# The reciprocal multiply and the layer norm scales handed to GpSimd in a fused attention and feed-forward layer

**Profile.** The page is one execution under the profiler, slowest core; times in us unless marked ns, Lnnn a source line. Parts: engine busy times, 40 slices in busy tenths (PEclk is TensorE's granted clock), DMA queues, the critical chain, the costliest instruction groups (busy, mean ns, idle before and its releaser), DMA issues.

```text
span 2279.9 us, 39602 instructions
## 1 busy us (share of the span) xinstructions
PE 2124.2 (93%) x13084; PEld 1093.3 (48%) x13084; DVE 2067.4 (91%) x3982; ACT 1645.7 (72%) x3137; POOL 1391.3 (61%) x1184
## 2 busy tenths in 40 slices
PE   4999999999999999999999999999999999999995
PEld 3445444445454455444445444444545444545443
DVE  5899999999999999999999999999999999999862
ACT  2477777777777777777777777777777777777662
POOL 5347766666766666776566676566676566576334
PEclk8799999999999999999999999999999999999987
DMA  6544445544355554444564444554435555444410
GB/s 150 110 107 103 104 91 130 129 111 103 95 106 113 129 128 101 103 98 98 128 131 106 102 100 91 129 129 115 98 96 106 113 129 123 102 103 93 89 29 24
DMA packets 133466, 242.09 MB, mean 106 GB/s; under 512 B 24848, under 2 KB 79760, under 8 KB 120976
## 3 DMA queue, kind: packets, MB, share of 16 engines
q1 hardware_dynamic: 133264, 239.56, 46.7%
HBM read 136.71 MB, written 83.89 MB: 97 GB/s over the span
## 4 chain that ended last, share of the span: by engine, by line
PE 42%; DVE 32%; issue 10%; SPq 4%; POOL 4%; ACT 4%; DMA 3%; DVEq 0%; POOLq 0%; ACTq 0%
PE d_ps L955 17%; DVE mx L694 17%; PE st_ps L893 12%; PE pv_ps L925 8%; POOL f_lo L465 4%; PE s_ps L911 3%; DVE sums L718 3%; SPq L318 2%; DVE ve L759 2%; PE d_ps L949 2%; SPq L329 2%; ACT probs L653 2%; DVE stats L748 2%; DVE attn L730 2%; DMA q_st<-mparts 1%
## 5 line engine op out<-in xcount | busy, mean ns | idle before, releaser
L653 ACT ACTIVATE probs<-st_ps 128x512 f32<-128x512 f32 x2048 | 1154.8, 597 | 505.2 <-PE st_ps L893 483.6
L694 DVE TENSOR_REDUCE mx<-s_ps 128x1 f32<-128x512 f32 x2048 | 1324.4, 676 | 117.4 <-PE s_ps L911 114.1
L893 PE MATMUL st_ps<-q_st,k_st 50*128 50x512 f32 x2048 | 804.4, 459 | 45.7 <-ACT probs L653 29.8
L911 PE MATMUL s_ps<-k_st,q_st 48*128 48x512 f32 x2048 | 815.8, 464 | 30.8 <-DVE mx L694 20.8
L893 PEld LDWEIGHTS st_ps<-q_st,k_st 50*128 50x128 f32 x2048 | 324.1, 186 | 664.3 <-ACT probs L653 450.5
L925 PE MATMUL pv_ps<-probs,v_ext 128*32 128x512 f32 x4096 | 549.7, 609 | 0.2 <-DVE sums L718 0.2
L473 POOL TENSOR_TENSOR rs<-ve,mhalf 128x2 f32<-128x2 f32 x128 | 90.3, 706 | 444.7 <-DVE mean L760 444.7
L911 PEld LDWEIGHTS s_ps<-k_st,q_st 48*128 48x128 f32 x2048 | 327.2, 186 | 61.7 <-DVE mx L694 50.8
L465 POOL TENSOR_TENSOR f_lo<-yn,f_hi 128x512 fp32r<-128x512 f32 x128 | 175.2, 1379 | 107.8 <-ACT f_hi L618 107.8
L435 POOL TENSOR_TENSOR parts<-parts 128x1024 fp32r<-128x1024 f32 x62 | 148.1, 2389 | 60.4 <-ACT parts L583 60.4
L723 DVE TENSOR_TENSOR sums<-sums,inv 128x256 f32<-128x256 f32 x128 | 164.0, 1281 | 4.4
(11 more groups left out here) (116 smaller groups left out, 3959.4 us busy)
## 6 DMA issues: line engine op xcount, KB each, us to landing
parts_scratch<-parts SPq DMA_DIRECT2D x64, 1024.0 KB, 4.5
q_st<-parts_scratch SPq DMA_DIRECT2D x128, 256.0 KB, 5.5
k_st<-parts_scratch SPq DMA_DIRECT2D x128, 256.0 KB, 6.6
xn<-in_L_attn_x_dram SPq DMA_DIRECT2D x32, 512.0 KB, 9.2
q_st<-parts_scratch SPq DMA_DIRECT2D x128, 128.0 KB, 7.0
k_st<-parts_scratch SPq DMA_DIRECT2D x128, 128.0 KB, 7.4
attnT<-attn SPq DMA_DIRECT2D x512, 32.0 KB, 2.0
y<-in_L_attn_x_dram SPq DMA_DIRECT2D x32, 512.0 KB, 6.5
```

The lines of the kernel that those rows point to most:

```text
L653: nc.scalar.activation(probs[:, u % SLOTS, j, :], st_ps[:, n % 2, :], ACT.Exp, scale=float(D) ** -0.5).then_inc(exp_done, 1)
L694: nc.vector.tensor_reduce(mx[:, col:col + 1], s_ps[:, ring_bank(n), :], AX.X, ALU.max).then_inc(max_done, 1)
L893: nc.tensor.matmul(st_ps[:, n % 2, :], k_st[par][row:row + SROWS + MROWS, slot, c * P:(c + 1) * P], q_st[par][row:row + SROWS + MROWS, slo ...
L911: nc.tensor.matmul(s_ps[:, ring_bank(n), :], q_st[at][row:row + SROWS, slot, qc * P:(qc + 1) * P], k_st[at][row:row + SROWS, slot, :], sta ...
```

**Old kernel.**

- median of 3 runs: 2280.6 us (2273.85 to 2281.94)
- the profiled execution: 2281.66 us, its span 2279.9 us
- TensorE (PE), busy: 2124.2 us, 93% of the span, 13084 matmuls
- VectorE (DVE), busy: 2067.4 us, 91%
- ScalarE (ACT), busy: 1645.7 us, 72%
- GpSimd (POOL), busy: 1391.3 us, 61%
- chain that ended last: PE 42%, DVE 32%, issue 10%, POOL 4%, ACT 4%
- granted TensorE clock, mean: 0.979

**Computes.**

```python
def _layernorm(x, axis=-1, eps=1e-05):
    m = jnp.mean(x, axis=axis, keepdims=True)
    v = jnp.var(x, axis=axis, keepdims=True)
    return (x - m) / jnp.sqrt(v + eps)
...
        q = rope(x @ Wq.T)
        k = rope(x @ Wk.T)
        v = x @ Wv.T
...
        dot = jnp.einsum('bhqd,bhkd->bhqk', q, k) / jnp.sqrt(jnp.float32(s))
        att = jax.nn.softmax(dot, axis=-1)
        out = jnp.einsum('bhqk,bhkd->bhqd', att, v)
        out = out.transpose(0, 2, 1, 3).reshape(b, t, h * s)
        return out @ Wu.T + bu
...
            xr = mu_r * x + (1.0 - mu_r) * x_prev
            xk = mu_k * x + (1.0 - mu_k) * x_prev
            r = jax.nn.sigmoid(jnp.einsum('btc,dc->btd', xr, W_r))
            k = jnp.einsum('btc,dc->btd', xk, W_k)
            k_act = jnp.square(jax.nn.relu(k))
            out = r * jnp.einsum('btc,dc->btd', k_act, W_v)
...
    x = x + _L0_attn_ref(_layernorm(x, axis=-1), L0_attn_Wq, L0_attn_Wk, L0_attn_Wv, L0_attn_Wu, L0_attn_bu)
    x = x + _L0_ffn_ref(_layernorm(x, axis=-1), L0_ffn_W_r, L0_ffn_W_k, L0_ffn_W_v, L0_ffn_mu_r, L0_ffn_mu_k)
```

**Change tried.** GpSimd multiplies by the reciprocals (`divide`), at four places of its list, and the reciprocal alone stays in stage 1 on VectorE. GpSimd also adds epsilon and changes the sign of the mean, straight from the mean and variance, in `scales`; the tiles between (`ve`, `mean`) go. GpSimd's differences of the token shift stand ahead of the sums of the rotary embedding, and VectorE's pieces stand at other places of its table: stage 1 follows stage 0 at once or one row maximum later, stage 2 comes at other places, and the residual, the statistics and the shifts move by one to three places.

```diff
 
-                def scales(s, n, stat, scale, ve, mean, rs, nm):
+                def scales(s, n, stat, scale, used, mv, rs, nm):
 
                     if s.active():
                         a, z = 2 * n, 2 * n + 2
-                        pool.wait_ge(stat, s.count(6, 3 * n + 3))
-                        nc.gpsimd.tensor_tensor(rs[:, a:z], ve[:, a:z], mhalf[:, :], ALU.pow).then_inc(scale, 1)
-                        pool.wait_ge(scale, s.count(4, 2 * n + 1))
-                        nc.gpsimd.tensor_tensor(nm[:, a:z], mean[:, a:z], rs[:, a:z], ALU.mult).then_inc(scale, 1)
+                        pool.wait_ge(stat, s.count(4, 2 * n + 2))
+                        if s.plus(-1).has(4, 2 * n + 2):
+                            pool.wait_ge(used, s.plus(-1).count(4, 2 * n + 2))
+                        nc.gpsimd.tensor_scalar(rs[:, a:z], mv[:, a:z, 1], EPS, None, ALU.add)
+                        nc.gpsimd.tensor_scalar(nm[:, a:z], mv[:, a:z, 0], -1.0, None, ALU.mult).then_inc(scale, 1)
+                        pool.wait_ge(scale, s.count(6, 3 * n + 1))
+                        nc.gpsimd.tensor_tensor(rs[:, a:z], rs[:, a:z], mhalf[:, :], ALU.pow).then_inc(scale, 1)
+                        pool.wait_ge(scale, s.count(6, 3 * n + 2))
+                        nc.gpsimd.tensor_tensor(nm[:, a:z], nm[:, a:z], rs[:, a:z], ALU.mult).then_inc(scale, 1)
+
+                def divide(s, g):
+                    if s.active():
+                        blocks = sums[:, :].rearrange("p (k r) -> p k r", r=32)
+                        pool.wait_ge(norm_step, s.count(3 * NG, 3 * g + 2))
+                        nc.gpsimd.tensor_tensor(blocks[:, :, 0:D], blocks[:, :, 0:D],
+                                                inv[:, :].rearrange("p (k r) -> p k r", r=1)
+                                                .to_broadcast([P, T // 32, D]), ALU.mult).then_inc(norm_step, 1)
...
                 finish(0)
+                divide(b.plus(-1), 3)
                 low_parts(b.plus(1), 1)
                 finish(1)
                 low_a(0)
                 add_bu()
                 low_a(1)
+                divide(b, 0)
                 for n in range(2):
-                    scales(b.plus(-1), n, ln2_stat, ln2_scale, ve2, mean2, rs2, nm2)
+                    scales(b.plus(-1), n, ln2_stat, ln2_scale, yn_done, mv2, rs2, nm2)
 
                 rope_mults(b.plus(2), 0, 0)
                 rope_mults(b.plus(2), 0, 1)
-                rope_sums(b.plus(2), 0)
                 difference(0)
                 difference(1)
+                rope_sums(b.plus(2), 0)
+                divide(b, 1)
                 low_f(0, 0)
                 low_f(0, 1)
                 low_r(0)
-                scales(b.plus(3), 0, ln1_stat, ln1_scale, ve1, mean1, rs1, nm1)
+                scales(b.plus(3), 0, ln1_stat, ln1_scale, xn_done, mv1, rs1, nm1)
                 low_r(1)
                 square(0)
                 low_parts(b.plus(2), 0)
                 square(1)
                 low_f(1, 0)
+                divide(b, 2)
                 low_f(1, 1)
                 rope_mults(b.plus(2), 1, 0)
                 rope_mults(b.plus(2), 1, 1)
                 rope_sums(b.plus(2), 1)
-                scales(b.plus(3), 1, ln1_stat, ln1_scale, ve1, mean1, rs1, nm1)
+                scales(b.plus(3), 1, ln1_stat, ln1_scale, xn_done, mv1, rs1, nm1)
...
-                        act.wait_ge(ln2_scale, s.count(4, 2 * n + 2))
+                        act.wait_ge(ln2_scale, s.count(6, 3 * n + 3))
...
                     elif stage == 1:
                         dve.wait_ge(norm_step, s.count(3 * NG, 3 * g + 1))
                         nc.vector.reciprocal(inv[:, :], blocks[:, :, D]).then_inc(norm_step, 1)
-                        dve.wait_ge(norm_step, s.count(3 * NG, 3 * g + 2))
-                        nc.vector.tensor_tensor(blocks[:, :, 0:D], blocks[:, :, 0:D],
-                                                inv[:, :].rearrange("p (k r) -> p k r", r=1)
-                                                .to_broadcast([P, T // 32, D]), ALU.mult).then_inc(norm_step, 1)
...
-                def layer_stats(s, n, stage, done, src, stats, mv, ve, nm, used):
-
-                    a, z = 2 * n, 2 * n + 2
-                    chunks, per, k = range(a, z), 6, 3 * n
+                def layer_stats(s, n, stage, done, src, stats, mv, used):
+
+                    chunks, per, k = range(2 * n, 2 * n + 2), 4, 2 * n
                     if stage == 0:
                         for c in chunks:
                             ins = nc.vector.bn_stats(stats[:, c, :], src[:, c, :])
                         ins.then_inc(done, 1)
                         return
                     dve.wait_ge(done, s.count(per, k + 1))
-                    dve.sem_inc(dve_passed, 1)
+                    if s.plus(-1).has(6, 3 * n + 3):
+                        dve.wait_ge(used, s.plus(-1).count(6, 3 * n + 3))
                     for c in chunks:
                         ins = nc.vector.bn_aggr(mv[:, c, :], stats[:, c, :])
                     ins.then_inc(done, 1)
-                    dve.wait_ge(done, s.count(per, k + 2))
-                    if s.plus(-1).has(4, 4):
-                        dve.wait_ge(used, s.plus(-1).count(4, 4))
-                    nc.vector.tensor_scalar(ve[:, a:z], mv[:, a:z, 1], EPS, None, ALU.add)
-                    nc.vector.tensor_scalar(nm[:, a:z], mv[:, a:z, 0], -1.0, None, ALU.mult).then_inc(done, 1)
...
                 extras = {(0, 0): [(gate_v, b.plus(-2), 0)], (0, 3): [(gate_v, b.plus(-2), 1)],
-                          (1, 0): [(normalise, prev, 3, 0)], (1, 1): [(normalise, prev, 3, 1)],
+                          (1, 0): [(normalise, prev, 3, 0), (normalise, prev, 3, 1)],
                           (1, 3): [(normalise, prev, 3, 2), (split_max, b, 1, 0)], (2, 0): [(split_max, b, 1, 1)],
                           (3, 3): [(split_xnT, 0)], (4, 0): [(split_xnT, 1)], (4, 3): [(residual, 0)],
-                          (5, 0): [(normalise, b, 0, 0), (stats2_of, 0, 0)], (5, 1): [(stats2_of, 0, 1)], (5, 3): [(residual, 1), (split_max, b, 2, 0)],
-                          (6, 0): [(split_max, b, 2, 1)],
-                          (6, 2): [(stats2_of, 1, 0)], (6, 3): [(stats2_of, 1, 1)],
-                          (7, 1): [(normalise, b, 0, 1)],
-                          (7, 3): [(normalise, b, 0, 2)],
-                          (8, 3): [(stats1_of, 0, 0)], (9, 0): [(normalise, b, 1, 0)], (9, 1): [(stats1_of, 0, 1)],
-                          (9, 2): [(split_max, b, 3, 0)], (9, 3): [(split_max, b, 3, 1), (shift, 1, 0)],
-                          (10, 0): [(shift, 1, 1)],
-                          (10, 3): [(shift, 0, 0)], (11, 2): [(shift, 0, 1)],
-                          (12, 1): [(normalise, b, 1, 1)],
-                          (12, 3): [(normalise, b, 1, 2)],
-                          (13, 0): [(normalise, b, 2, 0)], (13, 2): [(split_max, nxt, 0, 0)], (13, 3): [(split_max, nxt, 0, 1)],
-                          (14, 1): [(stats1_of, 1, 0)], (14, 3): [(stats1_of, 1, 1)],
-                          (15, 1): [(normalise, b, 2, 1)],
-                          (15, 3): [(normalise, b, 2, 2)]}
+                          (5, 0): [(normalise, b, 0, 0), (stats2_of, 0, 0)], (5, 1): [(stats2_of, 0, 1), (normalise, b, 0, 1)],
+                          (5, 2): [(residual, 1)], (5, 3): [(split_max, b, 2, 0)], (6, 0): [(split_max, b, 2, 1)],
+                          (6, 1): [(stats2_of, 1, 0)], (6, 2): [(stats2_of, 1, 1)],
+                          (7, 1): [(normalise, b, 0, 2)],
+                          (8, 0): [(stats1_of, 0, 0)], (8, 1): [(stats1_of, 0, 1)],
+                          (9, 0): [(normalise, b, 1, 0)], (9, 1): [(normalise, b, 1, 1)],
+                          (9, 2): [(split_max, b, 3, 0), (shift, 1, 0)], (9, 3): [(split_max, b, 3, 1), (shift, 1, 1)],
+                          (10, 2): [(shift, 0, 0)], (11, 1): [(shift, 0, 1)],
+                          (12, 0): [(normalise, b, 1, 2)],
+                          (13, 0): [(normalise, b, 2, 0)], (13, 1): [(normalise, b, 2, 1)],
+                          (13, 2): [(split_max, nxt, 0, 0)], (13, 3): [(split_max, nxt, 0, 1)],
+                          (14, 1): [(stats1_of, 1, 0)], (14, 2): [(stats1_of, 1, 1)],
+                          (15, 1): [(normalise, b, 2, 2)]}
```

More of the change, by code:

```diff
@@ L111, in layer_kernel @@
         nm1 = sb("nm1", [P, TC])
-        ve1 = sb("ve1", [P, TC])
-        mean1 = sb("mean1", [P, TC])
         rope_t = sb("rope_t", [P, 2, T])
@@ L132, in layer_kernel @@
         nm2 = sb("nm2", [P, TC])
-        ve2 = sb("ve2", [P, TC])
-        mean2 = sb("mean2", [P, TC])
         mixT = yn[:, :, :].rearrange("p (o c) d -> p o (c d)", o=CB)
@@ L556, in norm1 @@
                     if s.active():
-                        act.wait_ge(ln1_scale, s.count(4, 2 * (c // 2) + 2))
+                        act.wait_ge(ln1_scale, s.count(6, 3 * (c // 2) + 3))
```

(6 more changed lines are left out.)

**After the run.** The edit hardly moved the run time (-0.32%).

The kernel after the change takes 2273.79 us, the median of 20 runs (2265.06 to 2283.96); the kernel before takes 2279.64 us over 20 runs. The ratio is 0.9968, with a 95% interval of 0.9956 to 0.998: about 0.3% faster, where 3% was forecast. The profiled execution's span is 2272.4 us.

The account below looks back on a forecast made before the run. It took TensorE and VectorE to bound the kernel in turn, with TensorE the limit after the change; 2.1 us x 32 = 67 us off 2280.6 gives about 2215 us, 8 times in 10 between 2175 and 2265.

Parts of the forecast that it names:

- VectorE would no longer set the pace: On VectorE: busy time falls to some 56 us per sequence, below TensorE's 63 us, so TensorE takes over as the limit.
- the relief: On VectorE: three operations removed (reciprocal multiply, epsilon addition, sign change), 254.7 us or 8.0 us per sequence.
- 3.7 us of room per sequence: On TensorE: a sequence takes about 66.9 us against 63.2 us for 16 units; at most 3.7 us, some 115 us in all.
- 2.1 us of it would be won: Per sequence: somewhat over half the room gained, as late units and waits for DMA row maxima and GpSimd's low parts remain.
- GpSimd's added work was small enough: On GpSimd: four multiplies of 0.65 us and eight small operations add 4.5 us, about 49 us of 67.
- The strongest way to the other side: VectorE's second transpose of each group waits for GpSimd's multiply; 1 us late at four places, 128 us stalls, about 2340 us.

**Why the forecast of 2215 us was wrong.**

A step of the kernel handles one sequence of 32 and has 16 units, numbered from 0, of some 4 us each; in a unit TensorE makes score tiles, products of probabilities with the values, and one dense piece.

**The main cause.** The change did free VectorE, and took away what TensorE had waited for on it; but its pieces on GpSimd and in the DMA queue built waits of the same size elsewhere in the step. TensorE's counted idle time was 2.76 us per sequence before and 2.80 us after. The one whose removal gained the most time is shown by a run: with GpSimd's multiply of the first head group placed behind the first layer norm scales, and nothing else changed, the kernel took 2245.98 us and not 2273.79 us. In the changed kernel that 0.62 us multiply stands ahead of the scales, ScalarE waits 0.73 us for them in its own fixed order, the exponentials come late, and TensorE idles 0.71 us per sequence at unit 6, just as long as it had idled there (0.70 us) for VectorE's residual before.

**That VectorE would no longer set the pace: right.** Its busy time fell from 2067.4 to 1872.0 us, its share of the chain from 32% to 5%, and TensorE's waits on the banks of the row maxima from 50.8 to 10.4 us at the weight loads. The forecast had put the relief at 254.7 us, 8.0 us per sequence; it was 195 us, 6.1 us per sequence. Instructions that follow one another overlap in the trace, so without the three operations the busy time of the kernel before is only 223 us shorter, and what stayed on VectorE ran 27 us longer in the changed kernel: the mixes of the token shift took 128.3 instead of 109.8 us, the row maxima 1336.6 instead of 1324.4 us.

**That TensorE had 3.7 us of room per sequence: not settled.** This took one unit of 3.95 us times 16, and a sequence of 66.9 us; by the starts of the exponentials a sequence took 67.6 us. TensorE's counted idle time in the steady part of the kernel before was 2.76 us per sequence, 2.76 x 32 = 88 us, but the count leaves out waits that only the weight loads show. The fastest kernel measured, 2235.54 us, lies 48 us below the kernel before on the same chip, so at least that much room was there; whether 3.7 x 32 = 118 us were, no run shows.

**That 2.1 us of it would be won because the other waits remain as they are: this step failed.** They did not remain as they were. By unit, from the starts of the exponentials, the step won 1.02 us in unit 2, 0.55 in unit 10 and 0.37 in unit 11, 1.94 us in all and close to the forecast. It lost 0.80 us in unit 3 and 0.41 in unit 4, 0.22 in unit 6 and 0.31 in unit 9 (in this count the wait at the head of unit 4 lengthens unit 3). On balance a step became 0.3 us shorter and not 2.1. The attention rows were ready 1.9 us earlier (9.04 instead of 10.98 us into the step), but the DMA queue, in order too, stood at the store of GpSimd's low parts until 9.3 us, and the row maxima behind it went out only 0.3 us earlier. TensorE met them sooner and waited 1.24 us instead of 0.41.

**What the forecast didn't have at all: the clock.** In the kernel before, the granted clock stays at full speed from 88 to 2125 us. In the changed kernel a stretch in which TensorE was busy for 0.72 of 3.50 us was followed by 3.40 us at half clock, and 8 such half-clock stretches came, each behind a single wait of 1.4 to 2.8 us; steps with such a stretch are about 2.4 us longer, some 20 us together, of which the clock can account for at most 15 us (half of 30.7 us). Here waits gathered in one place of the step cost more than nearly the same idle time spread over it. The Trainium skill, page "TensorE: Matmul & The Clock Gate", section "HAM oscillation — how this bites in real kernels", tells of waits for DMA that lower the clock of the work behind them; the trace agrees, with the 0.50 behind the wait for the row maxima.

**That GpSimd's added work was small enough: right in size.** The new pieces are 5.0 us per sequence, forecast 4.5. The strongest way to the other side, VectorE held at its second transpose by a late multiply, didn't happen: its wait for the multiply is 3.7 us in the whole run. The harm came through pieces behind the multiply in GpSimd's list, not through the piece that reads its result.

**Was the relief of VectorE worth anything?** Yes, where nothing stands behind the multiply. With the scales ahead of it and the DMA store of GpSimd's low parts moved behind the attention rows, the kernel took 2235.54 us with the multiply on GpSimd and 2278.61 us with it on VectorE: 43 us. At the old places it was worth little: with the multiply left out altogether, and no work for GpSimd, the kernel before fell by 10.7 us only, as the wait for the row maxima at unit 4 grew from 0.41 to 0.90 us and half-clock stretches came up there too.

What stays open: how much of the rest, from 2235.54 to the forecast 2215 us, is the wait at unit 4 and how much the clock behind it. Moving the store of GpSimd's low parts behind the row maxima in the changed kernel took that wait away (1.24 to 0.15 us) but made one of 1.59 us at unit 8, and the time didn't move (2276.58 us). A kernel with fewer issues in that queue wasn't tried.

**What to carry to other kernels.**

When work moves to an engine with idle time, look at what stands behind it in that engine's program, and who waits for that: a piece of 0.62 us ahead of a short one with a waiting reader cost 27.8 us over 32 sequences. Before a forecast, list the waits of the bounding engine by place in the step and ask for each what ends second; there the gain stops. A DMA queue is one more engine with a fixed order: nine issues in a row, most of them of 0.5 to 0.7 us, were a path of 6.5 us.

**What the runs showed of the hardware.**

The same multiply on VectorE, with both operands in SBUF, took very different times by what GpSimd did beside it. Minimum, median and maximum in ns, first on VectorE in the kernel before and then on GpSimd in the kernel after:

```profile
L723 DVE TENSOR_TENSOR sums<-sums,inv x128: 424/1181/2343, 107.9 to 2234.6; 128x256 f32<-128x256 f32 x128
```

```profile
L482 POOL TENSOR_TENSOR sums<-sums,inv x128: 614/622/1082, 97.4 to 2228.5; 128x256 f32<-128x256 f32 x128
```

In the kernel before, 33 of the 128 took 424 to 426 ns, and none of these began while a GpSimd instruction was under way. The 95 longer ones all did, and each ended 278 to 284 ns after that GpSimd instruction had ended. In the kernel after it is GpSimd's multiply that is held: 98 of 128 took about 0.62 us, and the 30 that took about 1.07 us, all of the second head group, began while VectorE made a mix of the token shift and ended 0.48 us after it. At the new places VectorE's mean fell from 1281 to 742 ns. The Trainium skill says on the page "SBUF — State Buffer", section "SBUF: two separate sides", that such an operation of VectorE and one of GpSimd take turns at a shared pair of ports, each for the whole instruction. The trace agrees, with these 95 ends: the longest, 2343 ns, would be 424 ns and a wait of 1.9 us. The Trainium skill's page "Perfetto Trace Analysis", section "Optimizing Scalar/DVE Operations", adds that offloading between the two might not help for that reason; here the measurement decides, and it was worth 43 us at the better places.

Two DMA issues in the row behind the 1 MB store were slower: in the kernel after the second and third behind it took 1.34 and 0.81 us, where the same issue otherwise takes 0.59 us. With the store placed between the attention rows and the row maxima, it was the second issue behind it again, with 1.38 us against 0.65 us. Why is not shown.
